# Selective scan: both channel halves of a state in one instruction, decays in four PSUM banks

**Profiler page.** The page is one execution under the profiler, slowest core; times in us unless marked ns, Lnnn a source line. Parts: engine busy times, 40 slices in busy tenths (PEclk is TensorE's granted clock), DMA queues, the critical chain, the costliest instruction groups (busy, mean ns, idle before and its releaser), DMA issues. The chain is left out here.

```text
span 1648.2 us, 22417 instructions
## 1 busy us (share of the span) xinstructions
PE 1215.3 (74%) x5892; PEld 600.8 (36%) x5892; DVE 1207.6 (73%) x2132; ACT 845.1 (51%) x1287; POOL 771.7 (47%) x674
## 2 busy tenths in 40 slices
PE   5679684888888876991677985967567767776775
PEld 3445220222222216991344455932123322332332
DVE  6668683888888803552677453659799999999996
ACT  3533163777777775880122212467656555555552
POOL 3220206772000000005886161047798888888884
PEclk8789887999999997995677887999799999899998
DMA  3530066332111112442221422211000000000001
GB/s 113 176 114 1 4 206 210 100 98 63 45 44 43 22 27 84 133 123 81 69 74 62 155 59 69 81 49 32 0 1 0 1 1 1 0 0 1 0 1 51
DMA packets 133756, 98.69 MB, mean 60 GB/s; under 512 B 27247, under 2 KB 119873, under 8 KB 133665
## 3 DMA queue, kind: packets, MB, share of 16 engines
q1 hardware_dynamic: 125473, 80.86, 16.9%
q0 software_dynamic: 8192, 16.79, 3.3%
HBM read 48.89 MB, written 40.24 MB: 54 GB/s over the span
## 5 line engine op out<-in xcount | busy, mean ns | idle before, releaser
L1852 POOL TENSOR_TENSOR y_dbu<-y_du,y_bs 128x512 f32<-128x512 f32 x256 | 321.6, 1283 | 60.4 <-ACT y_bs L1932 59.6
L695 DVE TENSOR_REDUCE nmax_sb<-p_r 128x1 f32<-128x512 f32 x448 | 277.7, 681 | 54.8 <-PE p_r L566 54.4
L672 ACT ACTIVATE pr<-p_st 128x1024 f32<-128x1024 f32 x256 | 259.8, 1025 | 112.9 <-PE p_st L584 107.7
L1987 DVE TENSOR_TENSOR_SCAN y_h<-y_p_da,y_dbu 128x512 f32<-128x512 f32 x256 | 298.7, 1204 | 19.5 <-POOL y_dbu L1852 17.0
L1885 PE MATMUL y_p_y<-y_hc,ident_sb 128*128 128x512 f32 x512 | 266.0, 637 | 28.0 <-DVE y_yz L2005 16.2
L1947 ACT ACTIVATE y_p_da<-y_dl,A_neg_sb 128x512 f32<-128x512 f32 x256 | 177.0, 692 | 198.0 <-DVE y_h L1987 197.9
L566 PE MATMUL p_r<-ks_sb,qs_sb 48*128 48x512 bf16 x448 | 133.9, 396 | 72.3 <-DVE nmax_sb L695 38.0
L1885 PEld LDWEIGHTS y_p_y<-y_hc,ident_sb 128*128 128x128 f32 x512 | 97.8, 200 | 125.5 <-issue 63.6
L595 PE MATMUL p_o<-pr,va 128*32 128x512 f32 x1024 | 139.0, 615 | 0.8 <-ACT pr L672 0.4
L51 POOL DMA_INDIRECT a_table<-xn_sb,aslot_sb x96 | 93.0, 968 | 82.3 <-DMA b_table<-zeros 53.6
L584 PE MATMUL p_st<-qs_sb,ks_sb 64*128 64x512 bf16 x512 | 121.5, 389 | 3.5 <-ACT pr L672 3.1
(11 more groups left out here) (283 smaller groups left out, 2103.6 us busy)
## 6 DMA issues: line engine op xcount, KB each, us to landing
a_table<-zeros SPq DMA_DIRECT2D x1, 7168.0 KB, 27.5
axs<-a_table SPq DMA_DIRECT2D x28, 256.0 KB, 2.9
a_answers<-ay SPq DMA_DIRECT2D x28, 256.0 KB, 2.4
bw_sb<-in_L_ffn_gate_up_proj SPq DMA_DIRECT2D x1, 4096.0 KB, 14.0
q_parts<-qk_p SPq DMA_DIRECT2D x8, 384.0 KB, 2.6
k_parts<-qk_p SPq DMA_DIRECT2D x8, 384.0 KB, 3.3
qs_sb<-q_parts SPq DMA_DIRECT2D x32, 96.0 KB
ks_sb<-k_parts SPq DMA_DIRECT2D x32, 96.0 KB
```

The source lines that it names most:

```text
L672: nc.scalar.activation(pr[:, w % 2, 2 * x:2 * x + 2], p_st[:, x], ACT.Exp).then_inc(exp_done, 1)
L695: nc.vector.tensor_reduce(nmax[:, t, h:h + 1], p_r[:, bank("max", n)], AX.X, ALU.max, negate=True).then_inc(max_done, 1)
L1852: nc.gpsimd.tensor_tensor(dbu[:, n % 2, c], du[:, u, c], bs[:, n % 2], ALU.mult).then_inc(dbu_done, 1)
L1987: nc.vector.tensor_tensor_scan(h[:, n % 4, c], p_da[:, c], dbu[:, n % 2, c], 0.0, ALU.mult, ALU.add).then_inc(h_done, 1)
```

**Timings so far.**

- time, median of 3 runs: 1651.45 us (1648.5 to 1656.67)
- profiled execution: 1649.96 us, span 1648.2 us
- scans of the changed stage: start at 1166.4 us, the last at 1627.0 us
- busy in the 40 us from 1440 us: VectorE, GpSimd, TensorE, ScalarE: 38.72, 34.30, 30.18, 21.66 us

**Task.**

```python
def _selective_scan(u, delta, A, B, C, D):
    deltaA = jnp.exp(jnp.einsum('bld,dn->bldn', delta, A))
    deltaBu = jnp.einsum('bld,bln,bld->bldn', delta, B, u)
    def step(h, inp):
        dA, dBu, Ct = inp
        h = dA * h + dBu
        y = jnp.einsum('bdn,bn->bd', h, Ct)
        return (h, y)
    ...
    return y + u * D
...
y = _selective_scan(xs, delta, A, Bm, Cm, D_param)
y = y * jax.nn.silu(res)
return y @ out_proj_w + residual
```

**Patch.** A scan and a product now cover both halves of a state, 1,024 elements to a partition; the first decay of each half is a zero that VectorE writes once, and it starts the second half afresh. GpSimd's two products are joined in the same way. The decays get four banks, two states of two halves, and ScalarE makes those of the next state ahead of the scan of this one. B is spread and copied two states ahead. C has one PSUM bank instead of two; the projection shares the bank of B, so ScalarE copies it to SBUF (`os`), and VectorE adds it from there. delta*u for the next batch goes from VectorE to GpSimd, behind the product of state 10.

```diff
+        os = sb("os", [P, T, D])
+        p_da = own.enter_context(nc.psum_tensor("y_p_da", [P, 2, NC, L], F32))
+        p_bo = own.enter_context(nc.psum_tensor("y_p_bo", [P, L], F32))
+        p_c = own.enter_context(nc.psum_tensor("y_p_c", [P, L], F32))
...
+        p_o = p_bo[:].rearrange("p (t d) -> p t d", t=T)
...
+        OUT_AT = 5
...
+        def both(x):
+
+            return x.unsqueeze(1).to_broadcast([P, NC, L])
...
         @block.gpsimd
         def _(pool):
+            def step_times_u(b, u, first):
+
+                tok = bass.ds(b * L, L)
+                if not first:
+                    pool.wait_ge(dbu_done, (b - 1) * NS)
+                nc.gpsimd.tensor_tensor(du[:, u], R["delta"][:, :, tok], R["u"][:, :, tok], ALU.mult).then_inc(du_done, 1)
...
+                nc.gpsimd.tensor_tensor(hc[:, n % 4], h[:, n % 4], both(cs[:]), ALU.mult).then_inc(hc_pool, 1)
...
-                    for c in range(NC):
-                        if not (first and n < 2):
-                            pool.wait_ge(h_done, b * TILES + (n - 2) * NC + c + 1)
-                        nc.gpsimd.tensor_tensor(dbu[:, n % 2, c], du[:, u, c], bs[:, n % 2], ALU.mult).then_inc(dbu_done, 1)
+                    if not (first and n < 2):
+                        pool.wait_ge(h_done, b * NS + n - 1)
+                    nc.gpsimd.tensor_tensor(dbu[:, n % 2], du[:, u], both(bs[:, n % 2]), ALU.mult).then_inc(dbu_done, 1)
                     if n >= 2 and on_pool(n - 2):
                         times_c(b, n - 2, first)
+                    if n == 10 and after:
+                        step_times_u(b + 1, 1 - u, first)
...
         @block.tensor
...
+                if n == OUT_AT + 3 and not first:
+                    pe.wait_ge(o_kept, b)
+                nc.tensor.matmul(p_bo[:], pick[:, n], R["bc"][:, bass.ds(b * L, L)], start=True, stop=True).then_inc(b_done, 1)
...
+            def project(b, u, kept):
+                pe.wait_ge(yz_done, b + 1)
+                pe.wait_ge(b_kept, kept)
...
                 for n in range(NS):
-                    if n + 1 < NS:
-                        spread_b(b, n + 1, first)
-                    elif after:
-                        spread_b(b + 1, 0, False)
+                    if n + 2 < NS or after:
+                        spread_b(b, n + 2, first and n + 2 < NS)
...
+                    if n == OUT_AT and before:
+                        project(b - 1, 1 - u, b * NS + OUT_AT + 3)
...
         @block.scalar
...
+            def decays(b, u, n, first):
+                if n == 0:
+                    act.wait_ge(dl_done, b + 1)
+                if not (first and n < 2):
+                    act.wait_ge(h_done, b * NS + n - 1)
+                for c in range(NC):
+                    last = nc.scalar.activation(p_da[:, n % 2, c, 1:], dl[:, u, c, 1:], ACT.Exp,
+                                                scale=R["A_neg"][:, c, n:n + 1])
+                last.then_inc(da_done, 1)
...
+            def keep_out(b, first):
+                act.wait_ge(o_done, b + 1)
+                if not first:
+                    act.wait_ge(o_added, b)
+                nc.scalar.activation(os[:], p_o, ACT.Copy).then_inc(o_kept, 1)
+
+            def batch(b, u, first, before=True, after=True):
                 for n in range(NS):
...
                     if n + 1 < NS:
-                        keep_b(b, n + 1, first)
+                        decays(b, u, n + 1, first)
                     elif after:
-                        keep_b(b + 1, 0, False)
+                        decays(b + 1, 1 - u, 0, False)
+                    if n + 2 < NS:
+                        keep_b(b, n + 2, first)
+                    elif after:
+                        keep_b(b + 1, n + 2 - NS, False)
                     if n >= 1 and on_pool(n - 1):
                         keep_c(b, n - 1, first)
+                    if n == OUT_AT and before:
+                        keep_out(b - 1, isinstance(b, int) and b == 1)
...
         @block.vector
...
+                nc.vector.tensor_tensor_scan(h[:, n % 4].rearrange("p c t -> p (c t)"),
+                                             p_da[:, n % 2].rearrange("p c t -> p (c t)"),
+                                             dbu[:, n % 2].rearrange("p c t -> p (c t)"), 0.0,
+                                             ALU.mult, ALU.add).then_inc(h_done, 1)
...
+                nc.vector.tensor_tensor(hc[:, n % 4], h[:, n % 4], both(p_c[:]), ALU.mult).then_inc(hc_done, 1)
...
+                dve.wait_ge(o_kept, b + 1)
+                nc.vector.tensor_tensor(rows, rows, os[:], ALU.add).then_inc(o_added, 1)
...
-                    if n == 10 and after:
-                        step_times_u(b + 1, 1 - u, first)
...
+            nc.vector.memset(p_da[:, :, :, 0], 0.0).then_inc(da_zero, 1)
```

More of the change, by code:

```diff
@@ L1803, in state_space @@
         yz = sb("yz", [P, 2, NC, L])
-        p_b = own.enter_context(nc.psum_tensor("y_p_b", [P, L], F32))
-        p_da = own.enter_context(nc.psum_tensor("y_p_da", [P, NC, L], F32))
-        p_c = own.enter_context(nc.psum_tensor("y_p_c", [P, 2, L], F32))
+        os = sb("os", [P, T, D])
+        p_da = own.enter_context(nc.psum_tensor("y_p_da", [P, 2, NC, L], F32))
+        p_bo = own.enter_context(nc.psum_tensor("y_p_bo", [P, L], F32))
+        p_c = own.enter_context(nc.psum_tensor("y_p_c", [P, L], F32))
         p_y = own.enter_context(nc.psum_tensor("y_p_y", [P, NC, L], F32))
-        p_o = own.enter_context(nc.psum_tensor("y_p_o", [P, T, D], F32))
-        (du_done, b_done, c_done, b_kept, da_done, dbu_done, h_done, hc_done, y_sum, yu, yz_done, o_done, o_added) = (
+        p_o = p_bo[:].rearrange("p (t d) -> p t d", t=T)
+        (du_done, b_done, c_done, b_kept, da_done, dbu_done, h_done, hc_done, y_sum, yu, yz_done, o_done, o_kept, o_added) = (
             sem(n) for n in ("du_done", "b_done", "c_done", "b_kept", "da_done", "dbu_done", "h_done",
-                             "hc_done", "y_sum", "yu", "yz_done", "o_done", "o_added"))
-        dl_done, c_kept, hc_pool = sem("dl_done"), sem("c_kept"), sem("hc_pool")
+                             "hc_done", "y_sum", "yu", "yz_done", "o_done", "o_kept", "o_added"))
+        dl_done, c_kept, hc_pool, da_zero = sem("dl_done"), sem("c_kept"), sem("hc_pool"), sem("da_zero")
         block = own.enter_context(nc.Block())
-        TILES = NS * NC
         SHARE = 4
+        OUT_AT = 5
         def on_pool(n):
@@ L1822, in state_space, with hc_ready @@
         K_POOL = sum(on_pool(n) for n in range(NS))
-        HC_DVE = (NS - K_POOL) * NC
-        def hc_ready(b, n, c):
+        def both(x):
+            return x.unsqueeze(1).to_broadcast([P, NC, L])
+        def hc_ready(b, n):
             if n < 0:
@@ L1829, in hc_ready, with batch @@
             if on_pool(n):
-                return hc_pool, (b * K_POOL + n // SHARE) * NC + c + 1
-            return hc_done, b * HC_DVE + sum(not on_pool(m) for m in range(n)) * NC + c + 1
+                return hc_pool, b * K_POOL + n // SHARE + 1
+            return hc_done, b * (NS - K_POOL) + sum(not on_pool(m) for m in range(n)) + 1
         @block.gpsimd
         def _(pool):
+            def step_times_u(b, u, first):
[3 more added lines that the diff above has]
+                nc.gpsimd.tensor_tensor(du[:, u], R["delta"][:, :, tok], R["u"][:, :, tok], ALU.mult).then_inc(du_done, 1)
             def times_c(b, n, first):
                 pool.wait_ge(c_kept, b * K_POOL + n // SHARE + 1)
-                for c in range(NC):
[L1839 to L1845, removed]
+                pool.wait_ge(h_done, b * NS + n + 1)
+                if not (first and n < 4):
+                    pool.wait_ge(y_sum, b * NS + n - 3)
+                nc.gpsimd.tensor_tensor(hc[:, n % 4], h[:, n % 4], both(cs[:]), ALU.mult).then_inc(hc_pool, 1)
+            def batch(b, u, first, after=True):
                 pool.wait_ge(du_done, b + 1)
@@ L1848, in batch @@
                     pool.wait_ge(b_kept, b * NS + n + 1)
-                    for c in range(NC):
-                        if not (first and n < 2):
-                            pool.wait_ge(h_done, b * TILES + (n - 2) * NC + c + 1)
-                        nc.gpsimd.tensor_tensor(dbu[:, n % 2, c], du[:, u, c], bs[:, n % 2], ALU.mult).then_inc(dbu_done, 1)
+                    if not (first and n < 2):
+                        pool.wait_ge(h_done, b * NS + n - 1)
+                    nc.gpsimd.tensor_tensor(dbu[:, n % 2], du[:, u], both(bs[:, n % 2]), ALU.mult).then_inc(dbu_done, 1)
                     if n >= 2 and on_pool(n - 2):
                         times_c(b, n - 2, first)
+                    if n == 10 and after:
+                        step_times_u(b + 1, 1 - u, first)
+            step_times_u(0, 0, True)
             batch(0, 0, True)
             batch(1, 1, False)
-            with pool.Fori(1, B // 2) as i:
+            with pool.Fori(1, B // 2 - 1) as i:
                 for u in range(2):
```

(99 more changed lines are left out.)

**Predicted.** VectorE, working almost without a break with GpSimd close behind, sets the stage: 58.4 us a batch becomes 59.5, 8 us more over eight batches, plus 1 to 2 at the ends. Predicted 1661 us, range 1637 to 1680.

**After the run.** Change in run time: +1.5%.

The kernel got slower: 1677.57 us (median of 4 runs, 1673.59 to 1680.69) against 1651.53 us, ratio 1.0153 with a 95% interval of 1.0119 to 1.0187. That is 26 us more. The profiled execution took 1676.43 us with a span of 1674.3 us, 26.1 us over the one before.

A forecast was written before the change was run, and what follows sets the result against it.

The forecast's parts named there:

- Waits for delta*u*B after GpSimd's product: Scan that GpSimd will multiply to a later scan: 7.9 us against VectorE's 6.6, a stall of 1.3, where it was 0.7.
- state 8: In the batch with the projection, the 1.3 us stall after GpSimd's product would be replaced by the one of 2.5.
- state 7: ScalarE, held at state 5 by the projection, finishes state 7's exponentials after 5.6 us; VectorE wants them at 3.3: stall 2.5.
- The way to a faster kernel that it named: Joined GpSimd instructions run 2.4 and 2.6 us, projection's wait overlaps GpSimd's, stalls near 3 us a batch: 1641 us; faster 0.24.
- delta*u on GpSimd: In the group where GpSimd also does delta*u, 2.5 us more work makes the stall 2.4 us; VectorE loses 1.55 us per batch.
- Work saved: VectorE per batch: delta*u 1.55 us and 28 joined pairs 1.7 us removed, 3 us less, about 24 us in all.
- The addition of the output: VectorE's add_out, now reading the projection out of SBUF, may cost 0.2 us more.
- The ends: At the stage's two ends, 1 to 2 us more for the first delta*u and the last copy.
- The sum: Per batch 58.4 - 2.1 old stalls - 3.0 work + 6.2 new stalls = 59.5 us; over eight batches 8 us more.
- state 12: Stall of the scan after the group with delta*u on GpSimd, put at 2.4 us a batch.

**Why the forecast had the direction right and the loss too small.**

- **The main cause.** The change takes work off VectorE, but it makes the scan wait, for two reasons whose gains add when they are undone. One is the order on ScalarE: its copy of the projection of the batch before stands ahead of the decays and of the copy of C, so the scan waits 2.0 us a batch for decays and 2.2 to 2.4 us more for GpSimd. With that copy put behind them, and nothing else changed, the kernel took 1653.5 us instead of 1677.6. The other is that delta*u*B and the scan hand over whole states with two buffers: with both cut and handed over in halves the kernel took 1654.4 us, of which some 9 us are not shorter waits but a shorter addition of the output. With both edits it took 1630.2 us, 21 us under the 1651.4 of the kernel before. So the rest of the change does save time, and these two things took that and 26 us more. (The joined scans are not in that rest: with halves they are cut again.)
- **Waits for delta*u*B after GpSimd's product: size right, parts wrong.** The forecast had 0.1 + 2.5 + 2.85 + 2.5 = 7.9 us from the end of a scan to the scan three states on, against 6.6 us of work, a wait of 1.3. At the end of a batch it is 1.34 us in the trace (1.1 to 1.6 over the seven batches). But GpSimd's joined product took 2.36 us, not 2.85, and began about half a microsecond late, as the copy of C came late; that the two errors nearly cancel is luck.
- **The step that failed: state 8.** The forecast saw ScalarE stand still for the projection and put a wait of 2.5 us at state 7 "in the place of" the 1.3 at state 8 (the terms it lists add up to 5.5 us, which against 3.3 makes 2.2). It came to 2.0 us, but the wait at state 8 did not go; it grew to 2.2 to 2.4. The forecast had followed the decays behind the projection and not the copy of C that is behind them in the same queue, nor GpSimd's product that needs it. Those are 16.5 us in seven batches that the sum lacked.
- **The way to a faster kernel that it named.** It supposed that GpSimd's joined instructions run shorter and that the wait for the projection overlaps with GpSimd's, so that 3 us of waits a batch are left. The instructions did run shorter, 2.41 and 2.36 us. But the waits did not overlap: they came one after the other, at states 7 and 8. (By the forecast's own sum, waits of 3 us a batch give about 1636 us, not the 1641 it wrote.)
- **delta*u on GpSimd: too dear.** The forecast gave its group a wait of 2.4 us; it was 1.2 to 1.7. With delta*u back on VectorE the waits for delta*u*B fell by 6.3 us, VectorE had 14.3 us more to do, and the kernel took 1685.5 us, 8 us more.
- **Work saved: 24 us forecast, 22 measured, by terms that cancel.** The addition of the output was put at 0.2 us more a batch, for which no row was named; it took 2.02 us for 0.68, some 9 us in all. The gate's joined product took 1.3 to 1.4 us in a batch where two had taken 2.6 to 2.7, some 9 us less, which the forecast had not counted. Little of that is the joining: at the end of the stage, with GpSimd idle, two took 1.29 us and the joined one 1.23.
- **The ends.** The forecast gave 1 to 2 us; the first scan came 1.9 us later and the tail took 3.4 more. Another 2.1 us lie ahead of the stage, in code that is the same; over the five other traces the stage begins anywhere from 1161.7 to 1168.2 us, so they are taken for scatter and not for an effect of the change.
- **The sum.** Of the 26 us, 9.5 were forecast. The stage itself grew 18.75 us where about 9 were forecast. Its scans waited 54.5 us where the forecast had 6.2 in each of eight batches, 49.6, and the gate and the products 3.5 us that it had not counted. That the total of the waits came so near is luck: at state 7 they were 13.9 us for 20, at state 12 12.1 for 19.2, and that hides most of what was missing at state 8.

**What to carry to other kernels.**

ScalarE stood still for 3.94 us while everything behind the waiting copy of the projection stood still with it. When a copy that must wait for a far-off result is added to a queue, follow all that stands behind it, and what other engines wait for among that, not only the next instruction. Joining two instructions saved little where the second had begun before the first had ended (0.05 us a scan here: a pair took 2.33 us, one of them 1.20, the joined one 2.28). It also doubled the time until the next engine could begin, from 1.28 to 2.41 us for delta*u*B. Between two engines that were both nearly full (38.7 and 34.3 us busy of 40 before), with two buffers between them, that cost more here than it saved. Count the waits of a stage before and after: here VectorE's work fell by 22 us and its waits rose by 41.

**What the runs showed of the hardware.**

The addition of a batch's output reads two operands from SBUF now, and took 2.02 us in each of the seven batches where GpSimd was at work; in the tail, with GpSimd idle, the same instruction took 0.69. At 1443.09 us it began while GpSimd was in the delta*u*B that ended at 1444.56, and it ended at 1445.11, 0.55 us after. GpSimd's next instruction, delta*u, was in its turn longer, 2.79 us; with delta*u*B and the scan cut and handed over in halves the addition took 0.70 us, and delta*u 2.35. Scans and products with an operand in PSUM kept 2.28 and 1.19 us whatever GpSimd did. The Trainium skill, "SBUF — State Buffer", section "SBUF: two separate sides", describes this as an exclusive lock on a port pair that VectorE with two SBUF inputs and GpSimd share, held for the whole instruction; the trace agrees, with 2.02 against 0.69 us. VectorE's other instructions with two SBUF operands vary in the same way: delta*u, put back on VectorE, took 1.19 us in four batches and 3.2 in three.

What the longer addition alone is worth, no run shows. With only GpSimd's delta*u*B cut in two it fell to 0.90 us in the mean, 7.6 us less in all, but GpSimd's work grew from 306.8 to 328.2 us, the scan's waits on it from 40.6 to 49.2, and the kernel took 1678.6 us.
